# Graph attention layer on one core: head 3 of every odd tile turned by DMA transposes instead of TensorE

## The chip, the cores and the metric

The kernel runs on one core of a Trainium2 chip. The time is the device time of one execution in microseconds (us). Before the change the median of 3 runs is 444.44 us (444.34 to 446.25).

## The reference

The layer normalises `x` (2048 x 256), applies a ReLU and computes one graph attention layer with 4 heads of 256 columns; the heads' mean is added to `x`. What is cut here is the plain set-up of shapes.

```
h   = max(layernorm(x), 0)
ht  = (h @ W) per head                               # 4 x 2048 x 256
src = ht . a_src ;  dst = ht . a_dst                 # 4 x 2048 each
e   = leaky_relu(src[:, :, None] + dst[:, None, :], 0.01) + adj[None]
att = softmax(e, axis=-1)                            # 4 x 2048 x 2048
out = x + mean over heads of (att @ ht)
```

## The kernel before, in words

The 2048 nodes are cut into 16 tiles of 128 rows. A first part (about 75 us) normalises `x`, makes `ht` as a sum of two float16 parts and `src` and `dst`. The main part then goes through tiles `t` = 0 to 15 and heads `h` = 0 to 3. All five engines have an instruction list written out by hand; each list is executed in order, and semaphores are waited for.

For one head of one tile, a row of scores is 2048 long on 128 partitions (`e[:, h, :]`):

- ScalarE (ACT) `leaky(t, h)`, L424: leaky ReLU of `dst_rows` plus the tile's `src`, into `e`.
- VectorE (DVE) `scores(t, h)`, L618: adds the adjacency tile and finds the row maximum.
- ACT `exp(t, h)`, L432: the exponential and its row sum.
- The exponentials are split into two float16 parts (hi and lo) and transposed, because TensorE (PE) needs the source nodes on partitions. The result goes to `wt[:, h]`, one place for each head.
- PE `weighted_sum(t, h)`, L327: 16 blocks x 3 products (hi x hi, hi x lo, lo x hi) = 48 matmuls of 128 x 256 columns into PSUM `f_ps`.
- DVE `output(t, h)`, L657: scales by the inverse row sum and adds to `x_out`.

The transposes are done in two ways. Heads 0, 1 and 2 go by rows: `hi_rows` writes the hi part to `rows16` (ACT L448 for heads 1 and 2, DVE L632 for head 0), `lo_rows` the lo part (DVE L637), and SyncE's (SP) queue issues a DMA transpose for each part (`turn`, L198; `turned` counts their landings). `rows16` has three places, one for each of these heads. Head 3 goes by PE: `transpose_head` (L306) transposes 16 blocks of float32 into the PSUM tile `tp`, ACT `hi_head` (L440) copies two halves out as the hi part and DVE `lo_head` (L625) makes the lo part, both straight into `wt[:, 3]`.

PE's order is: `weighted_sum(t, 0)`, transposes of head 3 of tile t, `weighted_sum(t, 1)`, `(t, 2)`, `(t, 3)`, then the next tile. ACT and DVE work ahead of PE by most of a tile. SP's list for a tile is: turn head 0, store an output tile (L192), turn head 1, load a tile of `x` (L188), turn head 2, load the adjacency tile t+2 (L184). Before it turns a head, SP waits until PE has summed that head of the tile before (`sums_done`). `group(t, half)` numbers the use of `tp` for the semaphores.

Of the kernel before, what the change touches and what calls it, by code (L numbers as in the profile page):

```python
# [12 lines left out]
P = 128  # L13
# [15 lines left out]
def gat_layer(nc, x, adj, W, a, out):  # L29
# [3 lines left out]
    TILES = N // P  # L33
    KC = F // P
    HALF = TILES // 2
    TURNED = 3
    NH = HEADS * TILES
    BANK = 512
    LB = 4
# [1 line left out]
    COLS = LB * P  # L41
    TURN_INC = 2 * 16
    assert HEADS == 4 and KC == 2 and D == F and N == 2048

    ctx = ExitStack()
    with ctx:
        def sb(name, shape, dt):
            return ctx.enter_context(nc.sbuf_tensor(name, shape, dt))

        def sem(name):  # L50
            return ctx.enter_context(nc.semaphore(name))
# [4 lines left out]
        adj_sb = sb("adj_sb", [P, 2, N], F32)  # L56
        e = sb("e", [P, HEADS, N], F32)
        wt = sb("wt", [P, HEADS, 2, TILES, P], F16)
        rows16 = sb("rows16", [P, TURNED, 2, N], F16)
        neg_max = sb("neg_max", [P, HEADS], F32)  # L60
        row_sum = sb("row_sum", [P, 2, HEADS], F32)
        row_inv = sb("row_inv", [P, 2, HEADS], F32)
# [19 lines left out]
        def two_heads(h):  # L82
# [55 lines left out]
        hi_of_group = sem("hi_of_group")  # L138
        lo_of_group = sem("lo_of_group")
        hi_of_rows, lo_of_rows, turned = [  # L140
            [sem(f"{what}{h}") for h in range(TURNED)] for what in ("hi_of_rows", "lo_of_rows", "turned")]
        sums_done = sem("sums_done")
        size_ready = sem("size_ready")
        size_spread = sem("size_spread")
# [20 lines left out]

        def group(t, half):

            return TILES + 2 * t + half

        def half_head(t, part, half):  # L170
            return weights(t, HEADS - 1)[:, part, HALF * half:HALF * (half + 1)].rearrange("p c i -> p (c i)")
# [8 lines left out]
        @block.sync  # L180
        def _(sp):
            def load_adj(t):
                wait(sp, max_done, HEADS * (t - 1))
                sp.dma_start(adj_sb[:, t % 2, :], adj[bass.ts(t, P), :]).then_inc(adj_in[t % 2], 16)  # L184

            def load_x(t):
                wait(sp, out_written[t % 2], 16 * (t // 2))
                sp.dma_start(x_out[:, t % 2, :], x[bass.ts(t, P), :]).then_inc(x_in[t % 2], 16)  # L188

            def store(t):  # L190
                sp.wait_ge(acc_step, HEADS * (t + 1))
                sp.dma_start(out[bass.ts(t, P), :], x_out[:, t % 2, :]).then_inc(out_written[t % 2], 16)  # L192

            def turn(t, h):
                wait(sp, sums_done, heads_before(t - 1, h) + 1)
                for part, halves in enumerate((hi_of_rows, lo_of_rows)):
                    sp.wait_ge(halves[h], t + 1)
                    sp.dma_start_transpose(weights(t, h)[:, part], rows16[:, h, part]).then_inc(turned[h], 16)  # L198

            for tiles in (slice(0, 1), slice(1, LB)):  # L200
                sp.dma_start(x_sb[:, tiles, :], x_t[:, tiles, :]).then_inc(x_batch_in[0] if tiles.start else x_first_in, 16)
            for f in range(KC):
                sp.dma_start(w_sb[:, f, :], W_k[:, f, :]).then_inc(w_in[f], 16)
            for k in range(1, BATCHES):
                sp.dma_start(x_sb[:, LB * k:LB * (k + 1), :], x_t[:, LB * k:LB * (k + 1), :]).then_inc(
                    x_batch_in[k], 16)
            sp.dma_start(a_sb.rearrange("p h s d -> p (h s d)"), a.rearrange("h d o -> o (h d)").to_broadcast(
                [P, HEADS * 2 * D])).then_inc(a_in, 16)
            load_adj(0)
            load_x(0)  # L210
            load_x(1)
            for k in range(BATCHES):
                sp.wait_ge(rows_ready, k + 1)
                sp.dma_start(dst_dram[:, COLS * k:COLS * (k + 1)],
                             rows[HEADS:2 * HEADS, COLS * k:COLS * (k + 1)]).then_inc(dst_stored, 16)
            sp.wait_ge(dst_stored, 16 * BATCHES)
            for h in range(HEADS):
                sp.dma_start(dst_rows[:, h, :], dst_dram[h:h + 1, :].to_broadcast([P, N])).then_inc(dst_spread[h], 16)
            for t in range(TILES):
                turn(t, 0)  # L220
                if t >= 2:
                    store(t - 2)
                turn(t, 1)
                if t >= 2:
                    load_x(t)
                if t == 0:
                    sp.wait_ge(group_in_tp, TILES)
                    load_adj(1)
                turn(t, 2)
                if t + 2 < TILES:  # L230
                    load_adj(t + 2)
            store(TILES - 2)
            store(TILES - 1)
            for u in range(2):
                sp.wait_ge(out_written[u], 16 * (TILES // 2))
# [9 lines left out]
        def _(pe):  # L245
# [68 lines left out]
            def weighted_sum(t, h):  # L314
                if t == 0:
                    pe.wait_ge(src_ready, 1)
                else:
                    pe.wait_ge(acc_step, heads_before(t - 1, h) + 1)
                if h < TURNED:
                    pe.wait_ge(turned[h], TURN_INC * (t + 1))  # L320
                for c in range(TILES):
                    if t == 0 and h == 0:
                        pe.wait_ge(lo_of_group, c + 1)
                    if h == HEADS - 1 and c % HALF == 0:
                        pe.wait_ge(lo_of_group, group(t, c // HALF) + 1)
                    for w_part, ht_part in ((0, 0), (0, 1), (1, 0)):
                        last = pe.matmul(f_ps[:, h, 0:D], weights(t, h)[:, w_part, c, :],  # L327
                                         ht[:, ht_part, c, h * D:(h + 1) * D],
                                         start=(c == 0 and w_part == ht_part == 0),
                                         stop=(c == TILES - 1 and w_part == 1))  # L330
                last.then_inc(sums_done, 1)
# [37 lines left out]
            weighted_sum(0, 3)  # L369
            for t in range(1, TILES):  # L370
                weighted_sum(t, 0)
                transpose_head(t)
                for h in range(1, HEADS):
                    weighted_sum(t, h)

        @block.scalar
        def _(act):
# [36 lines left out]
            def leaky(t, h):  # L414
                if t == 0:
                    act.wait_ge(dst_spread[h], 16)
                    if h == 0:
                        act.wait_ge(src_ready, 1)
                        act.wait_ge(w_split, 1)
                elif h < TURNED:  # L420
                    act.wait_ge(lo_of_rows[h], t)
                else:
                    act.wait_ge(group_in_tp, group(t, 0))
                nc.scalar.activation(e[:, h, :], dst_rows[:, h, :], ACT.Prelu,  # L424
                                     bias=src_col[:, HEADS * t + h:HEADS * t + h + 1],
                                     alpha=SLOPE).then_inc(leaky_done, 1)
# [15 lines left out]

            def hi_rows(t, h):
                act.wait_ge(exp_done, HEADS * t + h + 1)
                wait(act, turned[h], TURN_INC * t)
                if t == 0 and h == 2:
                    act.wait_ge(group_in_tp, TILES)
                nc.scalar.activation(rows16[:, h, 0], e[:, h, :], ACT.Copy, scale=W_SCALE).then_inc(hi_of_rows[h], 1)  # L448

            act.dma_start(a_part[:, :], a.rearrange("h d o -> (h d o)").rearrange("(p q) -> p q", p=P)).then_inc(  # L450
                a_part_in, 16)
# [47 lines left out]
            leaky(1, 0)  # L499
            exp(0, 3)  # L500
            for t in range(1, TILES):
                leaky(t, 1)
                exp(t, 0)
                if t == 1:
                    leaky(t, 2)
                hi_head(t - 1)
                if t > 1:
                    leaky(t, 2)
                exp(t, 1)
                hi_rows(t, 1)  # L510
                leaky(t, 3)
                exp(t, 2)
                hi_rows(t, 2)
                if t + 1 < TILES:
                    leaky(t + 1, 0)
                exp(t, 3)
            hi_head(TILES - 1)

        @block.vector
        def _(dve):  # L520
# [107 lines left out]

            def hi_rows(t, h):
                dve.wait_ge(exp_done, HEADS * t + h + 1)  # L630
                wait(dve, turned[h], TURN_INC * t)
                nc.vector.tensor_scalar(rows16[:, h, 0], e[:, h, :], W_SCALE, None, ALU.mult).then_inc(  # L632
                    hi_of_rows[h], 1)

            def lo_rows(t, h):
                dve.wait_ge(hi_of_rows[h], t + 1)
                nc.vector.scalar_tensor_tensor(rows16[:, h, 1], e[:, h, :], W_SCALE, rows16[:, h, 0], ALU.mult,  # L637
                                               ALU.subtract).then_inc(lo_of_rows[h], 1)

            def invert_sums(t):  # L640
                u = t % 2
# [59 lines left out]
            scores(1, 0)  # L701
            invert_sums(0)
            for t in range(1, TILES):
                scores(t, 1)
                hi_rows(t, 0)
                lo_rows(t, 0)
                lo_head(t - 1)
                if t > 1:
                    output(t - 2, 3)
                scores(t, 2)  # L710
# [7 lines left out]
                invert_sums(t)  # L718
                output(t - 1, 2)
            output(TILES - 2, 3)  # L720
            lo_head(TILES - 1)
            for h in range(HEADS):
                output(TILES - 1, h)

# [21 lines left out]
```

## Time and profile before

| | |
|---|---|
| median of 3 runs | 444.44 us |
| the profiled execution: own time / span | 443.15 / 441.4 us |
| PE matmul busy | 427.3 us, 97% |
| PE weight load busy | 361.3 us, 82% |
| DVE busy | 381.2 us, 86% |
| ACT busy | 378.7 us, 86% |
| DMA transposes | 96, median 4.5 us from issue to landing |
| DMA, all | 80.30 MB, mean 182 GB/s |

The span is the stretch from the first to the last instruction that the profiler records; the execution's own time is a little longer. Durations in the trace are of one execution. A busy PE can be a PE whose matmuls only follow each other in a pipeline, so the chain of waits says more than the busy share.

### The profile page before, as it was taken

What the parts mean: (1) busy time and instruction counts of PE and PEld (TensorE: products, weight loads), DVE (VectorE), ACT (ScalarE), POOL (GpSimd) and SP (SyncE); (2) the same over time, 40 slices, a digit from 0 to 9 for tenths busy, and PEclk for the clock granted to TensorE, in tenths of its full rate; (3) what the DMA queues carried; (4) which work ended last, traced back from release to release, by engine and by line L of the source; (5) the groups of instructions that cost most, each with busy time, mean ns of one, the idle gap of its engine ahead of it and who ended that gap; (6) DMA issues with size and microseconds to landing.
All of it is one profiled execution on the core that took longest, in us unless ns stands there. A gap on an engine that the chain in (4) does not pass through costs nothing.

```text
span 441.4 us, 8608 instructions
## 1 busy us (share of the span) xinstructions
PE 427.3 (97%) x3664; PEld 361.3 (82%) x3664; DVE 381.2 (86%) x436; ACT 378.7 (86%) x311; POOL 0.7 (0%) x6
## 2 busy tenths in 40 slices
PE   8889979799999999999999999999999999999997
PEld 6544425788898989898989898989899898989896
DVE  3997489899999999898989899998999999999620
ACT  6466799899999998989898989898989999898510
POOL 0000000000000000000000000000000000000000
PEclk9999999999999999999999999999999999999999
DMA  8500749999999999999989899989998999995900
GB/s 283 219 0 3 294 136 154 276 180 217 187 223 200 233 187 217 173 228 178 223 172 215 180 221 173 227 156 237 167 214 170 205 191 193 211 192 109 208 8 14
DMA packets 209942, 80.30 MB, mean 182 GB/s; under 512 B 200800, under 2 KB 206944, under 8 KB 207216
## 3 DMA queue, kind: packets, MB, share of 16 engines
q1 hardware_dynamic: 209760, 79.74, 85.3%
q8 instruction: 29, 0.48, 0.4%
q14 instruction: 9, 0.07, 0.1%
q10 hardware_dynamic: 144, 0.01, 0.0%
HBM read 27.27 MB, written 2.13 MB: 67 GB/s over the span
## 4 chain that ended last, share of the span: by engine, by line
PE 81%; DVE 7%; ACT 6%; DMA 3%; SPq 1%; issue 1%; DVEq 0%
PE f_ps L327 70%; PE tp L306 6%; PE tp L294 4%; ACT e L432 2%; DMA wt<-in_x_dram 2%; DVE ht L590 2%; ACT e L424 1%; DMA adj_sb<-in_adj_dram 1%; ACT rows L448 1%; PE f_ps L270 1%; DVE e L618 1%; DVE rows L637 1%; DVE stats L535 1%; ACT ht L412 1%; SPq L198 1%; DVE e L574 1%
## 5 line engine op out<-in xcount | busy, mean ns | idle before, releaser
L327 PE MATMUL f_ps<-ht,wt 128*128 128x256 f16 x3072 | 338.3, 273 | 2.3 <-DVE ht L590 2.3
L327 PEld LDWEIGHTS f_ps<-ht,wt 128*128 128x128 f16 x3072 | 300.5, 98 | 37.4 <-DVE ht L590 2.6
L618 DVE CUSTOM_DVE_ANT_0 e<-e,adj_sb 128x2048 f32<-128x2048 f32 x64 | 146.1, 2283 | 5.3 <-ACT e L424 1.9
L432 ACT ACTIVATE e<-e,neg_max 128x2048 f32<-128x2048 f32 x64 | 127.5, 1992 | 1.1 <-DVE neg_max L618 1.1
L424 ACT ACTIVATE e<-dst_rows,src_col 128x2048 f32<-128x2048 f32 x64 | 127.5, 1993 | 0.6 <-DMA dst_rows<-dst_dram 0.6
L637 DVE SCALAR_TENSOR_TENSOR rows<-e,rows 128x2048 f16<-128x2048 f32 x48 | 110.0, 2291 | 16.9 <-ACT rows L448 16.4
L448 ACT ACTIVATE rows<-e 128x2048 f16<-128x2048 f32 x33 | 63.1, 1912 | 0.9
L440 ACT ACTIVATE wt<-tp 128x1024 f16<-128x1024 f32 x32 | 30.9, 1017 | 22.6 <-PE tp L306 22.6
L294 PE MATMUL tp<-adj_sb,rows 128*128 128x512 f16 x192 | 43.3, 379 | 6.0 <-DVE ht L590 5.2
L625 DVE SCALAR_TENSOR_TENSOR wt<-tp,wt 128x1024 f16<-128x1024 f32 x32 | 37.6, 1216 | 6.1 <-ACT wt L440 6.1
L294 PEld LDWEIGHTS tp<-adj_sb,rows 128*128 128x128 f16 x192 | 17.9, 98 | 30.0 <-DVE ht L590 8.6
L657 DVE SCALAR_TENSOR_TENSOR x_out<-f_ps,row_inv,x_out 128x256 f32<-128x256 f32 x64 | 30.6, 477 | 11.9 <-PE f_ps L327 11.8
L306 PE MATMUL tp<-ident,e 128*128 128x128 f32 x256 | 30.6, 273 | 0.2 <-ACT e L432 0.2
L306 PEld LDWEIGHTS tp<-ident,e 128*128 128x128 f32 x256 | 28.4, 140 | 0.6 <-ACT e L432 0.4
L412 ACT ACTIVATE ht<-tp 128x1024 f16<-128x1024 f32 x16 | 16.3, 1021 | 11.6 <-PE tp L294 11.5
L590 DVE SCALAR_TENSOR_TENSOR ht<-tp,ht 128x1024 f16<-128x1024 f32 x16 | 19.5, 1221 | 7.0 <-ACT ht L412 6.9
L632 DVE TENSOR_SCALAR rows<-e 128x2048 f16<-128x2048 f32 x15 | 18.3, 1222 | 0.0
L432 ACT ACTIVATION_READ_ACCUMULATOR e<-e,neg_max 128x1 f32 x64 | 12.1, 190 | 0.0
L338 PE MATMUL tp<-ident 128*128 128x256 f16 x66 | 9.8, 321 | 1.5 <-POOL ident L241 1.5
L535 DVE BATCH_NORM_STATS2 stats<-wt 128x6 f32<-128x256 f32 x16 | 5.7, 415 | 6.2 <-DMA wt<-in_x_dram 6.2
L338 PEld LDWEIGHTS tp<-ident 128*128 128x128 f16 x66 | 7.5, 116 | 3.3 <-POOL ident L241 1.5
L386 ACT ACTIVATE wt<-wt,shift,rstd 128x256 f32<-128x256 f32 x16 | 8.3, 587 | 0.2 <-DVE shift L553 0.2
(52 smaller groups left out, 69.1 us busy)
## 6 DMA issues: line engine op xcount, KB each, us to landing
adj_sb<-in_adj_dram SPq DMA_DIRECT2D x16, 1024.0 KB, 6.1
dst_rows<-dst_dram SPq DMA_DIRECT2D x4, 1024.0 KB, 8.0
x_out<-in_x_dram SPq DMA_DIRECT2D x16, 128.0 KB, 2.9
out_dram<-x_out SPq DMA_DIRECT2D x16, 128.0 KB, 2.5
wt<-in_x_dram SPq DMA_DIRECT2D x3, 512.0 KB, 8.1
wt<-rows SPq DMA_TRANSPOSE x96, 4.5
e<-in_L_gnn_W_dram SPq DMA_DIRECT2D x2, 512.0 KB, 5.7
rows<-in_L_gnn_a_dram SPq DMA_DIRECT2D x1, 1024.0 KB, 10.8
```

Of the source, the lines that this page charges most:

```text
L294: last = pe.matmul(tp[:, t % 2, BANK * b:BANK * (b + 1)], hT16(batch, y)[:, k, at:at + P], w16[:, z, k, BANK * b:BANK * (b + 1)], start=(y ...
L306: last = pe.transpose(tp[:, g % 2, b * P:(b + 1) * P], e[:, HEADS - 1, c * P:(c + 1) * P], ident[:, :])
L327: last = pe.matmul(f_ps[:, h, 0:D], weights(t, h)[:, w_part, c, :], ht[:, ht_part, c, h * D:(h + 1) * D], start=(c == 0 and w_part == ht_p ...
L424: nc.scalar.activation(e[:, h, :], dst_rows[:, h, :], ACT.Prelu, bias=src_col[:, HEADS * t + h:HEADS * t + h + 1], alpha=SLOPE).then_inc(l ...
L432: nc.scalar.activation(e[:, h, :], e[:, h, :], ACT.Exp, bias=neg_max[:, h:h + 1], scale=-1.0, accum_out=row_sum[:, t % 2, h:h + 1]).then_i ...
L440: nc.scalar.activation(half_head(t, 0, half), tp[:, g % 2, :], ACT.Copy, scale=W_SCALE).then_inc(hi_of_group, 1)
L448: nc.scalar.activation(rows16[:, h, 0], e[:, h, :], ACT.Copy, scale=W_SCALE).then_inc(hi_of_rows[h], 1)
L590: nc.vector.scalar_tensor_tensor(ht[:, 1, t, :], tp[:, t % 2, :], HT_SCALE, ht[:, 0, t, :], ALU.mult, ALU.subtract).then_inc(lo_of_group, 1)
L618: nc.vector.tensor_tensor_reduce(e[:, h, :], e[:, h, :], adj_sb[:, t % 2, :], -1.0, FLT_MAX, ALU.add, ALU.min, neg_max[:, h:h + 1]).then_i ...
L625: nc.vector.scalar_tensor_tensor(half_head(t, 1, half), tp[:, g % 2, :], W_SCALE, half_head(t, 0, half), ALU.mult, ALU.subtract).then_inc( ...
L637: nc.vector.scalar_tensor_tensor(rows16[:, h, 1], e[:, h, :], W_SCALE, rows16[:, h, 0], ALU.mult, ALU.subtract).then_inc(lo_of_rows[h], 1)
L657: nc.vector.scalar_tensor_tensor(x_out[:, u, :], f_ps[:, h, 0:D], row_inv[:, u, h:h + 1], x_out[:, u, :], ALU.mult, ALU.add).then_inc(acc_ ...
```

## The change

Head 3 of tile t goes by rows when t is odd, like heads 0 to 2, and by PE when t is even. `rows16` keeps its three places, but they no longer belong to heads: the heads that go by rows take them in turn, in the order of tiles and heads. The three semaphores of a place are counted with `turn_count`. In an odd tile's successor, ACT does `hi_rows(t-1, 3)` before `leaky(t, 1)` where it did `hi_head(t-1)` after `exp(t, 0)`; DVE does `lo_rows(t-1, 3)` before `scores(t, 1)` where it did `lo_head(t-1)` after `lo_rows(t, 0)`; SP turns head 3 ahead of head 0 of the next tile. PE leaves `transpose_head(t)` out in odd tiles and waits for the two transposes before `weighted_sum(t, 3)`. The rest is renaming.

```
-    TURNED = 3
+    ROW_SLOTS = 3
+    def by_rows(t, h):
+        return h < HEADS - 1 or t % 2 == 1
+    row_heads = [(t, h) for t in range(TILES) for h in range(HEADS) if by_rows(t, h)]
+    def slot(t, h):
+        return row_heads.index((t, h)) % ROW_SLOTS
+    def turn_count(t, h):
+        return row_heads.index((t, h)) // ROW_SLOTS + 1
...
-            return TILES + 2 * t + half
+            return TILES + 2 * sum(not by_rows(s, HEADS - 1) for s in range(t)) + half
...
             def turn(t, h):
                 wait(sp, sums_done, heads_before(t - 1, h) + 1)
                 for part, halves in enumerate((hi_of_rows, lo_of_rows)):
-                    sp.wait_ge(halves[h], t + 1)
-                    sp.dma_start_transpose(weights(t, h)[:, part], rows16[:, h, part]).then_inc(turned[h], 16)
+                    sp.wait_ge(halves[slot(t, h)], turn_count(t, h))
+                    sp.dma_start_transpose(weights(t, h)[:, part], rows16[:, slot(t, h), part]).then_inc(
+                        turned[slot(t, h)], 16)
...
             for t in range(TILES):
+                if t > 0 and by_rows(t - 1, HEADS - 1):
+                    turn(t - 1, HEADS - 1)
                 turn(t, 0)
...
+            if by_rows(TILES - 1, HEADS - 1):
+                turn(TILES - 1, HEADS - 1)
...
(PE)
-                if h < TURNED:
-                    pe.wait_ge(turned[h], TURN_INC * (t + 1))
+                if by_rows(t, h):
+                    pe.wait_ge(turned[slot(t, h)], TURN_INC * turn_count(t, h))
...
                 weighted_sum(t, 0)
-                transpose_head(t)
+                if not by_rows(t, HEADS - 1):
+                    transpose_head(t)
...
(ACT)
-                elif h < TURNED:
-                    act.wait_ge(lo_of_rows[h], t)
+                elif by_rows(t - 1, h):
+                    act.wait_ge(lo_of_rows[slot(t - 1, h)], turn_count(t - 1, h))
                 else:
                     act.wait_ge(group_in_tp, group(t, 0))
...
             def hi_rows(t, h):
                 act.wait_ge(exp_done, HEADS * t + h + 1)
-                wait(act, turned[h], TURN_INC * t)
+                wait(act, turned[slot(t, h)], TURN_INC * (turn_count(t, h) - 1))
...
             for t in range(1, TILES):
+                if by_rows(t - 1, HEADS - 1):
+                    hi_rows(t - 1, HEADS - 1)
                 leaky(t, 1)
                 exp(t, 0)
...
-                hi_head(t - 1)
+                if not by_rows(t - 1, HEADS - 1):
+                    hi_head(t - 1)
...
(DVE)
             for t in range(1, TILES):
+                if by_rows(t - 1, HEADS - 1):
+                    lo_rows(t - 1, HEADS - 1)
                 scores(t, 1)
                 hi_rows(t, 0)
                 lo_rows(t, 0)
-                lo_head(t - 1)
+                if not by_rows(t - 1, HEADS - 1):
+                    lo_head(t - 1)
```

ACT's and DVE's last instructions of head 3 of tile 15 change from `hi_head` and `lo_head` to `hi_rows` and `lo_rows`; DVE's `hi_rows` and `lo_rows` take the rotating place in the same way.

## Rows read from the trace of the kernel before

**Rows 1.** The page, busy tenths and granted clock in 40 slices of the span.
```profile
PE   8889979799999999999999999999999999999997
PEclk9999999999999999999999999999999999999999
```

**Rows 2.** Chain of waits in time order, its last pieces: start us, us, what.
```profile
400.09 20.96 PE f_ps L327 x192
421.05 1.75 PE tp L306 x16
422.80 15.73 PE f_ps L327 x144
```

**Rows 3.** Timeline, tiles 1 and 2: start us, us, engine line op, idle before.
```profile
102.70 0.19 ACT L432 ACTIVATION_READ_ACCUMULATOR e<-e,neg_max 128x1 f32 x1
102.94 1.97 PE L306 MATMUL tp<-ident,e 128*128 128x128 f32 x16 [0.16 <-ACT e L432]
103.53 0.98 SPq L184 DMA_DIRECT2D adj_sb<-in_adj_dram  x1
106.67 1.91 ACT L440 ACTIVATE wt<-tp 128x1024 f16<-128x1024 f32 x2
...
127.88 1.91 ACT L440 ACTIVATE wt<-tp 128x1024 f16<-128x1024 f32 x2
```

**Rows 4.** A steady tile's window: busy of PE, PEld, DVE, ACT, POOL, PEclk, DMA share, GB/s.
```profile
218.44:241.14 22.70, 22.70 (x210) 20.52 (x209) 21.09 (x21) 21.26 (x17) 0.00 (x0) 1.00 0.96 203
```

**Rows 5.** Timeline, ACT around tile 7.
```profile
217.66 1.94 ACT L440 ACTIVATE wt<-tp 128x1024 f16<-128x1024 f32 x2 [1.38 <-PE tp L306]
...
223.50 1.91 ACT L448 ACTIVATE rows<-e 128x2048 f16<-128x2048 f32 x1
...
234.93 0.18 ACT L432 ACTIVATION_READ_ACCUMULATOR e<-e,neg_max 128x1 f32 x1
```

**Rows 6.** Timeline, DVE around tile 7.
```profile
217.80 2.29 DVE L637 SCALAR_TENSOR_TENSOR rows<-e,rows 128x2048 f16<-128x2048 f32 x1
...
220.01 2.35 DVE L625 SCALAR_TENSOR_TENSOR wt<-tp,wt 128x1024 f16<-128x1024 f32 x2
...
237.03 2.29 DVE L618 CUSTOM_DVE_ANT_0 e<-e,adj_sb 128x2048 f32<-128x2048 f32 x1
...
245.37 2.28 DVE L618 CUSTOM_DVE_ANT_0 e<-e,adj_sb 128x2048 f32<-128x2048 f32 x1
```

**Rows 7.** Timeline, SP's queue around tile 7.
```profile
217.84 4.31 SPq L198 DMA_TRANSPOSE wt<-rows  x2
...
231.30 5.49 SPq L198 DMA_TRANSPOSE wt<-rows  x2
236.84 0.58 SPq L184 DMA_DIRECT2D adj_sb<-in_adj_dram  x1
```

**Rows 8.** Landing times: of line L198 alone, and the page's DMA issues (KB, us).
```profile
DMA to landing us min/median/max: 4.3/4.5/7.3
...
adj_sb<-in_adj_dram SPq DMA_DIRECT2D x16, 1024.0 KB, 6.1
out_dram<-x_out SPq DMA_DIRECT2D x16, 128.0 KB, 2.5
```

**Rows 9.** Windows of the DMA's pace, columns as in rows 4.
```profile
71.50:72.50 1.00, 1.00 (x8) 0.60 (x7) 0.71 (x2) 1.00 (x2) 0.00 (x0) 1.00 0.52 9
73.00:75.00 2.00, 2.00 (x21) 1.78 (x20) 1.34 (x2) 2.00 (x2) 0.00 (x0) 1.00 1.28 288
...
216.60:218.60 2.00, 2.00 (x20) 1.96 (x19) 1.97 (x4) 0.94 (x2) 0.00 (x0) 1.00 0.98 401
222.70:223.70 1.00, 1.00 (x11) 0.90 (x10) 1.00 (x2) 0.97 (x3) 0.00 (x0) 1.00 1.14 212
```

**Rows 10.** The page, DMA queues: packets, MB, share of 16 engines.
```profile
q8 instruction: 29, 0.48, 0.4%
```

More of the change, by code:

```diff
@@ L58, in gat_layer @@
         wt = sb("wt", [P, HEADS, 2, TILES, P], F16)
-        rows16 = sb("rows16", [P, TURNED, 2, N], F16)
+        rows16 = sb("rows16", [P, ROW_SLOTS, 2, N], F16)
         neg_max = sb("neg_max", [P, HEADS], F32)
@@ L140, in gat_layer @@
         hi_of_rows, lo_of_rows, turned = [
-            [sem(f"{what}{h}") for h in range(TURNED)] for what in ("hi_of_rows", "lo_of_rows", "turned")]
+            [sem(f"{what}{u}") for u in range(ROW_SLOTS)] for what in ("hi_of_rows", "lo_of_rows", "turned")]
         sums_done = sem("sums_done")
@@ L323, in weighted_sum @@
                         pe.wait_ge(lo_of_group, c + 1)
-                    if h == HEADS - 1 and c % HALF == 0:
+                    if not by_rows(t, h) and c % HALF == 0:
                         pe.wait_ge(lo_of_group, group(t, c // HALF) + 1)
@@ L444, in hi_rows @@
                 act.wait_ge(exp_done, HEADS * t + h + 1)
-                wait(act, turned[h], TURN_INC * t)
+                wait(act, turned[slot(t, h)], TURN_INC * (turn_count(t, h) - 1))
                 if t == 0 and h == 2:
                     act.wait_ge(group_in_tp, TILES)
-                nc.scalar.activation(rows16[:, h, 0], e[:, h, :], ACT.Copy, scale=W_SCALE).then_inc(hi_of_rows[h], 1)
+                nc.scalar.activation(rows16[:, slot(t, h), 0], e[:, h, :], ACT.Copy, scale=W_SCALE).then_inc(
+                    hi_of_rows[slot(t, h)], 1)
             act.dma_start(a_part[:, :], a.rearrange("h d o -> (h d o)").rearrange("(p q) -> p q", p=P)).then_inc(
@@ L516, in _ @@
                 exp(t, 3)
-            hi_head(TILES - 1)
+            if by_rows(TILES - 1, HEADS - 1):
+                hi_rows(TILES - 1, HEADS - 1)
+            else:
+                hi_head(TILES - 1)
         @block.vector
@@ L630, in hi_rows @@
                 dve.wait_ge(exp_done, HEADS * t + h + 1)
-                wait(dve, turned[h], TURN_INC * t)
-                nc.vector.tensor_scalar(rows16[:, h, 0], e[:, h, :], W_SCALE, None, ALU.mult).then_inc(
-                    hi_of_rows[h], 1)
+                wait(dve, turned[slot(t, h)], TURN_INC * (turn_count(t, h) - 1))
+                nc.vector.tensor_scalar(rows16[:, slot(t, h), 0], e[:, h, :], W_SCALE, None, ALU.mult).then_inc(
+                    hi_of_rows[slot(t, h)], 1)
             def lo_rows(t, h):
-                dve.wait_ge(hi_of_rows[h], t + 1)
-                nc.vector.scalar_tensor_tensor(rows16[:, h, 1], e[:, h, :], W_SCALE, rows16[:, h, 0], ALU.mult,
-                                               ALU.subtract).then_inc(lo_of_rows[h], 1)
+                u = slot(t, h)
+                dve.wait_ge(hi_of_rows[u], turn_count(t, h))
+                nc.vector.scalar_tensor_tensor(rows16[:, u, 1], e[:, h, :], W_SCALE, rows16[:, u, 0], ALU.mult,
+                                               ALU.subtract).then_inc(lo_of_rows[u], 1)
             def invert_sums(t):
@@ L720, in _ @@
             output(TILES - 2, 3)
-            lo_head(TILES - 1)
+            if by_rows(TILES - 1, HEADS - 1):
+                lo_rows(TILES - 1, HEADS - 1)
+            else:
+                lo_head(TILES - 1)
             for h in range(HEADS):
```

## The prediction

> **What bounds the kernel now.** I read the slices of the span first. TensorE (PE) is at 9 tenths from the ninth slice to the last but one, at a granted clock of 9 or more, the 2.4 GHz level, so the clock takes nothing [rows 1]. Then the chain of waits in order of time: from 102.94 us to 438.53 us it is PE alone, the same two pieces again and again, 1.75 us for 16 transposes of head 3 and 20.96 us for 192 matmuls, 22.71 us for a tile, and 15.73 us for the last 144 matmuls [rows 2]. A head is 48 matmuls, a third of that last piece: 5.24 us. PE waits for nobody there, and what leaves its queue leaves the time, until something else is late.
>
> Next the reserves. Left to itself ScalarE (ACT) needs 21.21 us for a tile (its first copy of head 3 starts at 106.67 and one tile later at 127.88 us, while it still lagged [rows 3]). Later it waits for PE 1.38 us in each tile [rows 5]. The 16 DMA engines show a share of 0.96 in a steady tile [rows 4]. That share passes 1 in short stretches, up to 1.28, so it counts packets that wait beside each other and is no occupancy; but the DMA is clearly the resource with the least to give, and this change gives it more.
>
> **What is removed.** In the odd tiles (1, 3, ... 15, eight of them) PE no longer transposes head 3: 8 x 1.75 = 14.0 us off PE's queue [rows 2].
>
> **ACT and DVE: exchanged one for one.** In those tiles ACT's copies of head 3 out of PSUM (two together, 1.94 us) give way to one `hi_rows` from SBUF (1.91 us). VectorE's (DVE) two halves of `lo_head` (2.35 us) give way to one `lo_rows` (2.29 us) [rows 5, 6]. So ACT still needs about 21.21 us, and DVE no more than before. PE will need 22.71 and 20.96 in turn, 21.84 on average, and stays the bound by 0.63 us a tile.
>
> The order moves. With tile 7 as the example (odd; in the trace of before its exponential of head 3 ends at 235.11 us [rows 5]): ACT runs `hi_rows(7,3)` at 235.1 to 236.9, `leaky(8,1)` to 238.8, `exp(8,0)` to 240.9, `leaky(8,2)` to 242.8. DVE, which starts nothing else before 237.03, does `lo_rows(7,3)` 237.0 to 239.2, then `scores(8,1)` to 241.4 instead of starting it at 237.03 [rows 6]. ACT asks for that score at 242.8: 1.4 us to spare. `hi_rows(8,0)` and `lo_rows(8,0)` follow until 244.9 and `scores(8,2)` can start at 245.3, where it did (245.37), for the `lo_head` that stood there is gone. I cost this at nothing. If the cover failed, ACT's own reserve is 2 x 0.63 = 1.25 us in two tiles, and only what is above that reaches PE. That `leaky(8,3)` now waits for `lo_rows(7,3)` (239.2) instead of PE's transposes costs nothing: it is asked for near 246.7.
>
> **SP's queue and the new wait.** PE now waits before head 3 of an odd tile for two transposes. In tile 7 PE would finish head 0 at 239.2 as before, skip the transposes, and reach head 3 after two heads, at 239.2 + 10.5 = 249.7. SP issues an adj load at 236.84 for 0.58 us [rows 7], then the first transpose at 237.4 and the second at 239.6, when `lo_rows` is done. Issue to landing was 4.5 us in the median and 7.3 at most [rows 8]: landing at 244.1 to 246.9, 2.8 to 5.6 us early. Queued behind it on SP are both transposes of head 0 of tile 8, a store and head 1. Head 0's rows are ready at 244.9 and PE asks for them at 239.2 + 3 x 5.24 = 254.9. With 4.5 to 7.3 us they land by 252.2 at the latest. The rotating places ask ACT or DVE to wait for the transpose three before: the closest is `hi_rows(8,2)` near 251, behind head 3's landing at 244 to 247. So in isolation each new wait is covered; what isn't covered is the sum on the queue, next.
>
> **The DMA sum over two tiles.** Two tiles held 12 transposes, two adj loads (1.05 MB each) and four small transfers (0.13 MB); they will hold 14 transposes, in 22.71 + 20.96 = 43.67 us. A transpose moves 128 x 2048 x 2 B = 0.524 MB. Fed one by one they ran at 212 GB/s (222.7 to 223.7 us), 2.47 us each; where the engines had fallen behind and found work waiting, at 288 GB/s (73 to 75 us), 1.82 us each [rows 9]. An adj load ran at 401 GB/s, 2.6 us, a small one by that 0.33 us. There are also short halts: 9 GB/s over a whole microsecond at 71.5. Queue 8 shows 29 instruction packets in the span, three in two tiles [rows 9, 10], and I estimate 1.0 us for each. Low end: 14 x 1.82 + 5.2 + 1.3 + 3 = 35.0 us. High end: 14 x 2.47 = 34.6; an adj load at its landing less that of a small one, 6.1 - 2.5 = 3.6 us; a small one at its issue time, 0.6; halts 3: 34.6 + 7.2 + 2.4 + 3 = 47.2 us [rows 8, 9]. PE's 43.67 lies between. SP's issue slots alone: a pair of transposes holds the queue 4.31 to 5.49 us, another transfer 0.58 [rows 7], so 7 pairs and 6 others make 33.7 to 41.9 of 43.67.
>
> I take about 44: a queue that is behind runs nearer to 288 GB/s (that is what "behind" did in rows 9), so it doesn't stay far behind. An excess of 0.3 to 0.7 us in two tiles over 6.5 such pairs, until the adj loads end, is 2 to 4.6 us, against a lead of 2.8 us before PE notices. I write down 1.3 us of waits; the ends of this term are 0 and 20 us (below).
>
> The Trainium skill (Advanced Engine Details and Errata, section X-Bar Transpose (TRN2)) expects 350 to 400 GB/s of DMA transposes. The measured 212 and 288 GB/s are below both, so the measurement decides; by the page a transpose would be 1.3 to 1.5 us, and the DMA could never be the bound.
>
> **The first turn.** At tile 1 ACT isn't ahead yet. `exp(1,3)` ends at 102.89, with `hi_rows` and `lo_rows` behind it (1.9 and 2.3 us) the rows are ready at 107.0 to 107.1, and 4.5 to 7.3 us later is 111.5 to 114.3, while PE (free at 102.78) reaches head 3 at 113.3: 0 to 1.0 us late. One tile on, `exp(2,3)` is due at 102.89 + 21.21 = 124.1, and PE is there at 102.78 + 20.96 = 123.7: 0.4 us. The sum is 0.4 to 1.4, I take 0.7, since the adj load issued at 103.53 stands ahead of these transposes [rows 3].
>
> **The last tile.** Head 3 of tile 15 is transposed by DMA too. `exp(15,3)` and the output that stands before `lo_rows(15,3)` are done about 18 us after PE starts the transposes of tile 14; PE wants head 3 of tile 15 at 33.2 us after. Nothing is added, and the end (one head, one output, a store) is unchanged.
>
> **Sum.** 443.15 us is the profiled execution's own time (span 441.4). 443.15 - 14.0 + 0.7 + 1.3 = 431.15 us. The median of the runs shown lies 1.29 us above it (444.44), so 432.4 us.
>
> **Rivals.**
> (a) *The DMA queue eats part.* Two tiles cost 44.7 to 46 us of DMA instead of 44. Over 6.5 pairs, less 2.8 us of lead, PE waits 3.9 to 12.3 us instead of 1.3: 435 to 443.4 us in the runs. For it: the share of 0.96 and the high end of the sum. Against it: the faster rate when behind. 0.22, nearly all of it below 442.
> (b) *The DMA becomes the bound outright; slower than before.* Place: head 3 of every odd tile, where PE waits for its second transpose. Price: at 47.2 us, 6.5 x (47.2 - 43.67) - 2.8 = 20.1 us of waits instead of 1.3: 444.44 - 14.0 + 0.7 + 20.1 = 451.2 us. It decides from where the waits exceed 13.3 us, a DMA cost of (13.3 + 2.8) / 6.5 + 43.67 = 46.1 us in two tiles. 0.09. The Trainium skill (Perfetto Trace Analysis, section What "DMA-bound" means) says that an issuing sequencer whose track is solid DMA slices is itself the limit; SP's track would be solid under this rival, while by rows 7 the six transposes and three others of a tile filled 14.7 to 18.2 of 22.71 us of it.
> (c) *ACT takes over.* If the new order makes ACT or DVE idle 2 us more than I count in two tiles, 0.75 us in each pair is over the reserve, 5 us in all: 437 us. Against it: the walk above finds 1.4 us to spare. 0.05.
> (d) *It does nothing for the time* because PE's matmuls then wait elsewhere by the same 1.75 us: in the chain of before PE waits for no DMA [rows 2]. 0.03.
>
> **Chances and range.** The forecast (waits of 0 to 4 us, runs between 430.4 and 435) has 0.61. No change that can be told apart is within 0.5%, 2.2 us, of 444.44. Faster: 0.61, 0.19 of (a), 0.05 of (c): 0.85. Same: 0.03 of (a) and 0.03 of (d): 0.06. Slower: 0.09. The range goes from 429.9, a little under the sum without any wait, to 440.
>
> **What would show it.** PE's L306 transposes in 8 groups of 16 instead of 16; two-tile period 43.67 us and PE idle nearly nothing, any idle of PE put down to the DMA of `wt` before head 3 of odd tiles; ACT's wait for PE near 1.3 us in two tiles instead of 2.8; SP's slots closer together. It is wrong if PE shows repeated waits on transposes of more than 0.7 us in two tiles (then (a) or (b)), if ACT's wait for PE is gone while PE waits for `exp` (then (c)), or if landing times grow beyond 10 us.

## The result, and the profile after

The changed kernel takes 456.65 us (median of 4 runs, 453.26 to 457.53) against 444.68 us before (median of 4): a ratio of 1.025, 95% interval 1.020 to 1.031. A repetition on another chip gave 453.71 against 444.54 us, a ratio of 1.022 (1.016 to 1.028). The forecast was 432.4 us, a gain; it became a loss. Executions more than 1.5% above the fastest one of their kernel are left out of the ratios and their intervals. What came true is rival (b), the one that ended on the slower side.

The page of the changed kernel, its slices and queue 1; the rows of before are in [rows 1], and queue 1's share was 85.3% there:

```profile
PE   7999987999799979997999799989997999969997
...
PEclk9899999999899999998999999999999999999999
DMA  8500859999999999999999999999999999999990
...
q1 hardware_dynamic: 243040, 88.13, 96.8%
...
wt<-rows SPq DMA_TRANSPOSE x112, 5.1
```

PE has a dent about every fourth slice where it had none. The DMA row is 9 from the seventh slice to the last but one. A transpose now needs 5.1 us to land where the median was 4.5 [rows 8].

Its waits (who waited for whom: us in total, times, longest us) name the transfer that PE waits for:

```profile
DVE rows L664 <- ACT rows L467: 29.7, 27, 3.5
PEld f_ps L345 <- issue: 21.9, 10, 3.5
PE f_ps L345 <- DMA wt<-rows: 20.6, 11, 3.2
ACT wt L459 <- PE tp L324: 17.6, 7, 3.7
...
ACT rows L467 <- DMA wt<-rows: 12.4, 8, 2.8
```

L345 is the line of the matmuls that was L327, L324 the transposes of L306, L467 ACT's `hi_rows`. The third row had no counterpart before. The last one is ACT waiting for a rotating place to come free, so the places matter too, once the queue is late.

Its chain in order of time (start us, us, what), two tiles of it and the transposes of the tiles after:

```profile
174.95 1.75 PE tp L324 x16
176.70 26.21 PE f_ps L345 x240
202.91 3.12 SPq L211
206.04 0.04 issue
206.08 5.16 DMA wt<-rows
211.24 0.14 issue
211.38 12.31 PE f_ps L345 x96
223.69 1.75 PE tp L324 x16
...
271.97 1.75 PE tp L324 x16
...
317.00 1.75 PE tp L324 x16
...
353.98 10.64 PE f_ps L345 x96
364.62 1.75 PE tp L324 x16
```

In [rows 2] this chain is PE alone. Here it leaves PE after 240 matmuls (heads 1 to 3 of tile 4, 0 and 1 of the odd tile 5) for the issue and landing of tile 5's head 3, and comes back to PE for head 3 and the next head, 96 matmuls; PE did head 2 in between. From 223.69 to 364.62 us are three pairs of tiles, 47.0 us each on average; from 174.95, four, 47.4 us each; single pairs take 45.0 to 48.7 us. In the repetition five pairs from 174.44 us took 46.8 us each, one of them 43.7. PE's own work in a pair is 43.67 us, and the pair took 45.42 us before.

The chain names PE as what released SP's issue at 202.91 us. That would make a ring, PE waiting for SP and SP for PE, but the issue did not need that sum. It needs head 3 of tile 4, which PE had summed at 192.4 us (174.95 + 1.75 + 15.73), and the rows of tile 5's head 3, whose lo part VectorE finished at 197.6 us:

```profile
195.35 2.29 DVE L664 SCALAR_TENSOR_TENSOR rows<-e,rows 128x2048 f16<-128x2048 f32 x1 [0.17 <-ACT rows L467]
...
199.81 0.90 SPq L197 DMA_DIRECT2D adj_sb<-in_adj_dram  x1
200.81 13.83 SPq L211 DMA_TRANSPOSE wt<-rows  x4
```

SP came to it only at 200.81 us, and its first transpose, right behind the adjacency load, held SP for 5.2 us. So the queue was late, not the order of waits.

The last line of the quoted pair holds a second loss. 96 matmuls took 12.31 us, where [rows 2] give 5.24 us for 48, so 10.48. Windows of the changed kernel, columns as in [rows 4]:

```profile
206.00:211.30 5.30, 2.14 (x20) 1.66 (x17) 4.72 (x4) 2.90 (x3) 0.00 (x0) 1.00 1.35 205
213.20:215.20 2.00, 2.00 (x11) 1.44 (x10) 1.93 (x1) 2.00 (x3) 0.00 (x0) 0.50 1.21 218
```

PE was busy 2.14 of 5.30 us, and a little later its granted clock is 0.50, the 1.2 GHz level: 11 matmuls in 2 us where about 18 fit (5.24 us for 48). It does not follow every wait. In this execution PE waited 2.5 us or longer five times; the 96 matmuls behind the waits of 2.5, 3.2 and 2.8 us took 12.31 us, and those behind another wait of 3.2 us took 10.64. No part of the prediction priced this cost. Over the whole span the matmul group shows both losses (busy, mean ns, then idle before and its releasers):

```profile
L345 PE MATMUL f_ps<-ht,wt 128*128 128x256 f16 x3072 | 343.9, 275 | 23.8 <-DMA wt<-rows 20.6 <-DVE ht L616 2.3 <-DVE x_out L684 0.9
```

Before, the same group was busy 338.3 us with 2.3 us idle. So 21.5 us are new waits and 5.6 us are matmuls at the lower clock; less the 14.0 us of removed transposes that is +13.1 us. The spans differ by 455.7 - 441.4 = 14.3 us, and 1.2 us are left, of which 0.6 stand in the start (the first transposes begin at 85.74 instead of 85.15 us). This adds up where PE's time went; it doesn't say that the time would be 5.6 us shorter at the full clock, for what PE saves in its matmuls it may spend in its next wait (see the run with PE's time put back).

### The profile page after: what moved, and what is told of

It is laid out like the page before. It is cut to its first block, busy times and chain, and to the rows that moved or that the text cites. A ratio compares the mean times of both kernels' runs of the same rounds, so it can differ in the third digit from the quotient of the medians.

```text
span 455.7 us, 8344 instructions
## 1 busy us (share of the span) xinstructions
PE 420.6 (92%) x3536; PEld 349.7 (77%) x3536; DVE 380.9 (84%) x428; ACT 378.6 (83%) x303; POOL 0.7 (0%) x6
## 4 chain that ended last, share of the span: by engine, by line
PE 73%; DMA 11%; SPq 6%; ACT 6%; DVE 3%; issue 0%
PE f_ps L345 64%; DMA wt<-rows 9%; SPq L211 6%; PE tp L312 4%; PE tp L324 3%; ACT ht L431 2%; DMA e<-in_L_gnn_W_dram 1%; ACT e L451 1%; ACT e L443 1%; PE f_ps L288 1%; DVE ht L616 1%; PE f_ps L279 1%; ACT rows L467 1%; DVE e L600 1%; DVE e L644 1%; PE tp L356 1%
## 5 line engine op out<-in xcount | busy, mean ns | idle before, releaser
L345 PE MATMUL f_ps<-ht,wt 128*128 128x256 f16 x3072 | 343.9, 275 | 23.8 <-DMA wt<-rows 20.6
L345 PEld LDWEIGHTS f_ps<-ht,wt 128*128 128x128 f16 x3072 | 302.2, 99 | 64.2 <-issue 21.9
L664 DVE SCALAR_TENSOR_TENSOR rows<-e,rows 128x2048 f16<-128x2048 f32 x56 | 128.3, 2291 | 30.4 <-ACT rows L467 29.7
L467 ACT ACTIVATE rows<-e 128x2048 f16<-128x2048 f32 x41 | 78.4, 1911 | 13.3 <-DMA wt<-rows 12.4
L459 ACT ACTIVATE wt<-tp 128x1024 f16<-128x1024 f32 x16 | 15.5, 1019 | 17.6 <-PE tp L324 17.6
L651 DVE SCALAR_TENSOR_TENSOR wt<-tp,wt 128x1024 f16<-128x1024 f32 x16 | 18.8, 1218 | 1.9 <-ACT wt L459 1.8
L324 PE MATMUL tp<-ident,e 128*128 128x128 f32 x128 | 15.3, 273 | 0.0
L324 PEld LDWEIGHTS tp<-ident,e 128*128 128x128 f32 x128 | 14.2, 140 | 0.1
```

Source lines behind the costliest of these rows:

```text
L324: last = pe.transpose(tp[:, g % 2, b * P:(b + 1) * P], e[:, HEADS - 1, c * P:(c + 1) * P], ident[:, :])
L467: nc.scalar.activation(rows16[:, slot(t, h), 0], e[:, h, :], ACT.Copy, scale=W_SCALE).then_inc(hi_of_rows[slot(t, h)], 1)
L664: nc.vector.scalar_tensor_tensor(rows16[:, u, 1], e[:, h, :], W_SCALE, rows16[:, u, 0], ALU.mult, ALU.subtract).then_inc(lo_of_rows[u], 1)
```

## The experiments

Theory 1: the DMA transfers are the bound, two tiles of them cost about 47 us, whatever the lists' order. It has two forms: 1a, one queue limits them and the DMA engines have room; 1b, the engines themselves are full. Theory 2: the order of the lists, the three rotating places above all, costs the time. Each edit is against the changed kernel unless it says otherwise. The queue cost of 47.7 us in the expectations was a first reading; the chain above gives 47.0 to 47.4.

**No loads of the adjacency tiles 2 to 15.** The kernel leaves them out and uses the first two tiles' data instead.

```
-                if t + 2 < TILES:
-                    load_adj(t + 2)
...
-                    dve.wait_ge(adj_in[t % 2], 16 * (t // 2 + 1))
+                    dve.wait_ge(adj_in[t % 2], 16)
```

> The changed kernel without the adjacency loads of tiles 2 to 15: the scores of these tiles use the two tiles that are in already, so that part of the result is left out. Theory 1 (the one DMA queue on SP is the bound: two tiles of transposes and loads take 47.7 us of it): each load took 3.4 to 3.9 us of the queue, two tiles then take 40 to 41 us, under PE's 43.67, so PE is the bound again: 431 to 433 us. Theory 2 (the order of the hand-written lists, above all the three rotating places that make ACT wait 12.4 us, is what costs): the loads have no part in it, 450 us or more.

Measured: 430.04 us (429.2 to 431.28) against 444.86 before, ratio 0.967 (0.963 to 0.971). PE's chain in this kernel is whole again:

```profile
256.12 1.75 PE tp L322 x16
257.87 41.92 PE f_ps L343 x384
299.79 1.75 PE tp L322 x16
301.54 41.92 PE f_ps L343 x384
343.46 1.75 PE tp L322 x16
```

Two tiles take 43.67 us, with the new order, the three places and all 112 transposes in it. Theory 2 is out, and the undisturbed part of the prediction (430.4 us without any wait) came out within 0.4 us.

**Half of each of these loads.** The other half of the data is left out.

```
-                sp.dma_start(adj_sb[:, t % 2, :], adj[bass.ts(t, P), :]).then_inc(adj_in[t % 2], 16)
+                cols = slice(0, N if t < 2 else N // 2)
+                sp.dma_start(adj_sb[:, t % 2, cols], adj[bass.ts(t, P), cols]).then_inc(adj_in[t % 2], 16)
```

> The changed kernel with adjacency loads of tiles 2 to 15 that bring only the first 1024 of the 2048 columns; the other half of the scores uses older data, so that part of the result is left out. Theory 1 (one queue, served in order, is the bound): half of each load's 3.4 to 3.9 us goes, so two tiles fall from 47.7 to about 44 to 44.4 us, PE's 43.67 is just under that, and nearly the whole loss goes: 431 to 436 us. A theory in which a fixed cost of each load counts (its issue, its place in line) and not its length: 445 us or more.

Measured: 434.45 us (432.8 to 435.67) against 445.47, ratio 0.974 (0.972 to 0.977). Pair interval (chain) and PE's remaining wait (waits), of this kernel:

```profile
260.00 1.75 PE tp L325 x16
...
303.67 1.75 PE tp L325 x16
```
```profile
PE f_ps L346 <- DMA wt<-rows: 0.9, 1, 0.9
```

43.67 us a pair again, but for the one pair with that wait. It is the length of the transfers that counts. If a load takes 3.4 to 3.9 us of the queue, the estimate in the expectation, half of it is 1.7 to 1.95 us; two such halves were enough, so the queue had been over PE's pace by less than about 3.9 us in two tiles. That fits the 3.3 to 3.7 us of the chain.

**PE's removed time put back.** In odd tiles PE runs 16 matmuls on the identity where the transposes were.

```
                 if not by_rows(t, HEADS - 1):
                     transpose_head(t)
+                else:
+                    pe.wait_ge(lo_of_group, group(t, 0))
+                    stay_busy(16)
```

> The changed kernel, but in odd tiles PE runs 16 matmuls of 128 x 256 columns on the identity (0.107 us each, 1.75 us together) where its transposes were: the transfers of the changed kernel and PE's work of the kernel before. Theory 1 (the transfers are the bound and PE waits for them): nearly all of it lies in PE's waits, so the time stays at 455 to 459 us. If PE's list counts fully beside the waits: 456.65 + 8 x 1.75 = 470.7 us.

Measured: 453.77 us (452.54 to 456.86). The changed kernel, repeated beside it:

> The changed kernel once more, for a comparison on the same chip with the three above: 453 to 458 us.

Measured: 453.71 us (451.62 to 457.5). 14.0 us of PE work more, and the time is the same to 0.1 us. Waits of the kernel with PE's time put back, then of the repeated changed kernel:

```profile
PE f_ps L345 <- DMA wt<-rows: 7.1, 9, 2.1
```
```profile
PE f_ps L345 <- DMA wt<-rows: 14.8, 10, 3.4
```

PE's waits are 7.7 us shorter, and the matmul group, at a higher mean granted clock (0.996 against 0.985), was busy 341.4 us instead of 343.6. That is 9.9 of the 14.0 us; 0.9 us are in the spans of the two profiled executions (450.7 and 449.8), and the other 3 us are not traced. PE isn't the bound of the changed kernel.

**The loads from a queue of their own.** First from GpSimd, in the changed kernel and in the kernel before:

```
+            for t in range(2, TILES):
+                pool.wait_ge(max_done, HEADS * (t - 1))
+                pool.dma_start(adj_sb[:, t % 2, :], adj[bass.ts(t, P), :]).then_inc(adj_late[t % 2], 16)
```

> The changed kernel with the adjacency loads of tiles 2 to 15 issued by GpSimd, in a queue of their own, everything else as it was. Theory 1a (the transposes are paced by how one queue is fed, 212 GB/s, and everything stands in line behind them; the 16 engines have room beside that): the loads run beside the transposes, two tiles take 14 x 2.5 = 35 us plus four small transfers, PE is the bound: 431 to 435 us. Theory 1b (the 16 engines themselves are full): the bytes are the same, 453 to 457 us.

> The kernel before with the adjacency loads of tiles 2 to 15 issued by GpSimd. PE was the bound and the loads were hidden: 444 to 445 us under every theory; a change of more than 1 us would mean that a load from GpSimd has a cost of its own.

Measured for the changed kernel: 462.07 and 464.66 us (ratio 1.041, 1.035 to 1.047), and two executions at 469.63 and 479.25; for the kernel before: 452.47 us (449.83 to 454.76), against 444.86. The kernel before lost 7.6 us by it, where nothing was expected. Its waits and its chain say where:

```profile
PE f_ps L329 <- DMA wt<-rows: 7.5, 1, 7.5
```
```profile
81.02 13.70 DMA wt<-rows
94.72 0.14 issue
94.85 17.66 PE f_ps L329 x144
112.52 1.75 PE tp L308 x16
114.26 20.96 PE f_ps L329 x192
135.22 1.75 PE tp L308 x16
```

It is one wait in tile 0, for a transpose that landed after 13.7 us, and the 144 matmuls behind it took 17.66 us instead of 15.73: GpSimd issued its first load at 76.73 us, beside the transposes of tile 0's head 2, where SP's list in the kernel before had issued it at 83.22 us, behind them. From 112.52 us on a tile takes 22.71 us as in [rows 2]. Loads from GpSimd thus cost the steady tiles of the kernel before nothing, and the changed kernel, which gained nothing by them, speaks against theory 1a. How much of its own loss is the start isn't known.

Then from ACT's queue, behind `exp(t, 3)`, which waits for the same maxima anyway:

```
+            def load_adj(t):
+                act.wait_ge(max_done, HEADS * (t - 1))
+                act.dma_start(adj_sb[:, t % 2, :], adj[bass.ts(t, P), :]).then_inc(adj_late[t % 2], 16)
...
                 exp(t, 3)
+                if t + 2 < TILES:
+                    load_adj(t + 2)
```

> The changed kernel with the adjacency loads of tiles 2 to 15 issued from ScalarE's own DMA queue, behind exp(t, 3), all bytes as before. It separates what the loads from GpSimd could not, since those cost 8 us even without the change. Theory 1a (the engines have room beside a queue of transposes that moves 212 GB/s): the loads fill the room, 431 to 438 us, with ACT's 0.6 to 0.9 us for each issue inside its reserve or a little above. Theory 1b (transposes and loads take the engines' time in turn, whichever queue they come from): 453 to 458 us. More than 458 us: two queues disturb each other, as GpSimd's did.

Measured: 449.91 and 451.25 us, a ratio of 1.011 (1.007 to 1.014) to the 445.47 beside them, and two executions at 464.24 and 464.42. Neither form of theory 1 named this: 1a said 431 to 438 us, 1b 453 to 458, and more than 458 us was to mean that two queues disturb each other. The first two lie a few us under the changed kernel (453.71 and 456.65) and about 12 us over 1a's range, although about 7 us in two tiles had left SP's queue. A part of the loss can be the one queue's; most of it is not. The profile is of the execution at 464.42 us, so its long waits aren't used here. No kernel before with loads from ACT was run; the nearest to it is the kernel with four tiles by rows, below. Its profile (443.23 us) shows loads from ACT beside the transposes on SP's queue, two stretches of it; then a stretch with a load on SP's queue alone, in the changed kernel:

```profile
210.60:216.60 6.00, 6.00 (x58) 5.39 (x56) 5.45 (x7) 6.00 (x5) 0.00 (x0) 1.00 1.09 266
255.40:262.30 6.90, 6.90 (x65) 6.18 (x64) 6.74 (x8) 6.90 (x5) 0.00 (x0) 1.00 1.08 224
```
```profile
202.00:206.00 4.00, 4.00 (x39) 3.60 (x37) 4.00 (x5) 3.97 (x4) 0.00 (x0) 1.00 0.90 261
```

From two queues they moved 224 to 266 GB/s together, from one queue 261. That is what theory 1b expects: loads and transposes take the same engines' time in turn, from whichever queue. It supports 1b and doesn't prove it, for the changed kernel has no such profile.

**Fewer tiles.** One line, with `t % 4 == 3` (tiles 3, 7, 11, 15), `t % 8 == 7`, `t > 0 and t % 3 == 0`, or `t % 4 == 3 or t == 13`:

```
-        return h < HEADS - 1 or t % 2 == 1
+        return h < HEADS - 1 or t % 4 == 3
```

> Head 3 goes by rows in tiles 3, 7, 11 and 15 alone. Theory 1: two tiles without the extra pair take 42.5 us of the queue, so four tiles with one pair more take 90.1 us; PE needs 89.1 us, and 90.8 before. The queue is the bound by a little in the middle, the last tile is free: 439 to 442 us. Theory 2 (a cost of order in each tile after an odd one, (456.65 - 444.68 + 14) / 8 = 3.2 us each): 444.7 + 4 x 1.5 = 450.7 us.

> Head 3 goes by rows in tiles 7 and 15 alone. The queue has room (eight tiles with one pair more take 175.5 us of it, PE needs 179.9), so each skipped block of transposes is worth its 1.75 us: 444.7 - 3.5 = 441.2 us, 440 to 442.

> Head 3 goes by rows in tiles 3, 6, 9, 12 and 15. Theory 1: a tile without the extra pair takes 21.3 us of the queue, so three tiles with one pair of 5.05 take 69.0 us, PE needs 66.4, and 68.1 before. Between tile 3 and tile 12 the queue is the bound by 2.6 us in three tiles, 3 x 2.6 = 7.7, less a lead of 2.8 us: 444.7 - 8.75 + 4.9 = 440.9 us, 439.5 to 443. If the loss were by extra pairs and not by their density, five pairs at (456.65 - 444.68) / 8 = 1.5 us each would give 452 us.

> Head 3 goes by rows in tiles 3, 7, 11, 13 and 15. After tile 13 no adjacency load is left (3.4 to 3.9 us each), so two tiles cost about 40 us of the queue there. Theory 1: 1.75 us under the 439.2 us of the kernel with tiles 3, 7, 11 and 15: 437 to 438.5 us.

> Tiles 3, 7, 11 and 15 by rows, with the adjacency loads from ScalarE's queue. PE is the bound with the loads in SP's queue (439.2 us). Theory 1a: no change or up to 1 us less. Theory 1b: the same. If a load from a second queue has a cost of its own in the transposes: 441 us or more.

| tiles by rows | measured, us | before beside it | ratio, 95% |
|---|---|---|---|
| 7, 15 | 442.39 | 444.54 | 0.993 (0.991 to 0.996) |
| 3, 7, 11, 15 | 439.19 | 444.86 | 0.986 (0.982 to 0.991) |
| 3, 6, 9, 12, 15 | 439.84 | 444.54 | 0.990 (0.987 to 0.993) |
| 3, 7, 11, 13, 15 | 439.3 | 445.47 | 0.987 (0.983 to 0.990) |
| 3, 7, 11, 15, loads from ACT | 443.46 | 445.47 | 0.994 (0.992 to 0.997) |
| eight odd tiles | 456.65 | 444.68 | 1.025 (1.020 to 1.031) |

The row with loads from ACT has 12 executions, two of them (447.5 and 447.83 us) not in its ratio. The same edit gains 1.4% in four tiles and loses 2.5% in eight; the order of the code around each such tile is identical. Two expectations were missed by a little: 442.39 us for tiles 7 and 15 (440 to 442 expected) and 439.3 us with tile 13 (437 to 438.5 expected), whose profile has one wait of PE of 3.0 us for a transpose; so tile 13 gave nothing, and the queue wasn't free there. In the kernel with tiles 7 and 15 the chain shows tile 7's share of the gain, 43.67 us for two tiles (219.92 to 263.59):

```profile
197.22 1.75 PE tp L324 x16
198.96 20.96 PE f_ps L345 x192
219.92 1.75 PE tp L324 x16
221.67 41.92 PE f_ps L345 x384
263.59 1.75 PE tp L324 x16
```

But the medians differ by 2.2 us and not 3.5, and the profile with tiles 7 and 15 has its first transposes of head 3 at 88.92 us instead of 85.15. That is start-up, and its windows 0 to 30 and 60 to 90 us name what differs:

```profile
0.00:30.00 30.00, 24.49 (x134) 15.02 (x135) 20.26 (x65) 15.41 (x27) 0.70 (x6) 0.94 0.51 185
...
60.00:90.00 30.00, 25.30 (x161) 16.02 (x159) 25.55 (x23) 28.42 (x23) 0.00 (x0) 0.94 0.81 175
```

The granted clock averages 0.94 in both, where the profile of before has 1.00; 0.06 of 60 us is 0.8% of the span, a mean clock of 0.992. It is no property of the kernel: the dips come and go between executions, also of the kernel before. Of the executions of before that were taken beside these, two had a mean clock of 1.000 over the whole span and took 443.39 and 443.46 us; five had 0.992 and took 444.94 to 446.37. With tiles 7 and 15 the one at 1.000 took 439.66 us and the six at 0.992 took 441.84 to 442.97. At equal clock the gain is 3.8 and 3.0 us (medians), around the 3.5 forecast; the plain medians say 2.2 because fewer executions of before had both dips. For tiles 3, 7, 11 and 15 both comparisons give 5.8 us of the 7.0 removed. What decides whether an execution has the dips is open.

Loads from ACT in the four-tile kernel cost about 3.5 us (ratio 0.994 against 0.986), and PE waited 4.1 us in all for transposes, where the profile with the loads on SP's queue shows no such wait; so the second queue has a price of its own here.

## Why the prediction was wrong, step by step

*What bounds the kernel before; what is removed.* Right. Without the loads every pair of tiles is 1.75 us shorter and the kernel 14.8 us faster, against 14.0 forecast.

*ACT and DVE exchanged one for one, the new order free.* Right as long as the queue is on time, by the kernel without loads: in its chain two tiles are 43.67 us of PE.

*Each wait in isolation covered by 2.8 to 5.6 us.* The arithmetic was right for one pair behind an idle queue. It used landing times of a queue that was never full. Tile 5's rows were ready at 197.6 us and its second transpose landed at 211.2 us, 13.6 us later, where 4.5 to 7.3 us were allowed.

*The first turn.* Forecast 0.4 to 1.4 us, taken as 0.7. The first wait, in tile 1, was 2.5 us (2.3 in the repetition).

*The last tile.* Right: the chain ends with 288 matmuls in 31.61 us without a wait.

*The DMA sum over two tiles: the step that failed.* The ends were 35.0 and 47.2 us and the pairs took 46.8 to 47.4 us on average, the upper end itself. The value taken was "about 44", on the ground that a queue that is behind runs near 288 GB/s. The windows show where that pace occurs and where not, here in the changed kernel (columns as in [rows 4]):

```profile
254.40:256.00 1.60, 1.60 (x17) 1.43 (x16) 1.60 (x3) 1.60 (x2) 0.00 (x0) 1.00 1.88 158
256.90:258.50 1.60, 0.00 (x0) 0.00 (x0) 1.60 (x2) 0.73 (x2) 0.00 (x0) 1.00 1.28 289
259.00:262.00 3.00, 2.34 (x15) 1.82 (x16) 0.91 (x3) 2.39 (x2) 0.00 (x0) 0.74 1.14 219
```

and SP's queue in that time, four transposes without a gap:

```profile
249.01 13.21 SPq L211 DMA_TRANSPOSE wt<-rows  x4
```

289 GB/s follows a slow stretch (158 GB/s) and was seen for 1.6 us. Then, with the queue issuing one transpose right behind the other, the pace is 219 GB/s, 2.39 us a transpose. In [rows 9] the order is the same, 9 GB/s at 71.5 us right ahead of 288 at 73. A burst after a halt was taken for the pace of a standing queue, and that put the likely value 3 us a pair under the high end. With 14 x 2.39 = 33.5 us and the other terms at their high values the sum is 46.1 us; with them at their low values it would be 43.0, so those terms were near their high ends too. That SP's first transpose behind a load took 5.2 us where 2.4 is usual fits the high value of a load (3.6 us); halts and small transfers weren't measured one by one. With 3.5 us a pair in place of 0.3, rival (b)'s own sum gives 451.2 us.

*The rest of the miss.* From 451.2 to 453.7 or 456.65 us two things are candidates, and no run parts them. The lead of 2.8 us that (b) takes off before PE notices a late queue wasn't there: PE waited 2.5 us in tile 1 already and 2.4 us in tile 3. And 5.6 us of PE's time went to the lower clock, priced nowhere; but 14 us of PE work put back changed nothing in the time, so it isn't shown that these 5.6 us did.

*The rivals.* (b) named place and mechanism and carried 0.09. Its condition (46.1 us in two tiles) was met. For (a), the share of 0.96 [rows 4] was a true warning: the slack in the DMA of before was about one pair of transposes for every three to four tiles, by the table of tiles. (c) and (d) didn't occur. As for the Trainium skill's sign of an issue-bound queue (Perfetto Trace Analysis, section What "DMA-bound" means), an issuing track of solid slices: SP's track had stretches like the one above, yet with the loads moved off it the kernel took 450 us at best and not 431 to 438, so the track alone didn't tell which of the two limits was met.

## What to carry to other kernels

Before work is moved from the bound engine to the DMA, add up the transfers of one full period at their slowest sustained pace and compare the sum with the new, shorter period; a pace seen in a short burst is no pace of a full queue. If the sum is near the period, move a part of the work: here head 3 of every fourth tile gained 1.4%, and of every second tile lost 2.5%. Leaving out an unrelated load of the same queue tells in one run whether the DMA is the bound. Compare executions at the same mean granted clock where a gain is as small as the start-up's dips.

## What the runs showed of the hardware

- A full queue of transposes moved 205 to 219 GB/s in the windows above; 288 and 289 GB/s came for 1.6 to 2 us right after a slow stretch.
- A plain load of 1 MB and transposes moved 261 GB/s together from one queue, and 224 to 266 GB/s from two.
- In the kernel before, adjacency loads issued by GpSimd cost one wait of 7.5 us, for a transpose that took 13.7 us to land beside the first of them; its steady tiles kept their 22.71 us. Why that one took so long was not followed up.
- Three of five waits of PE of 2.5 us or more were followed by a granted clock of 0.50 (12.31 against 10.48 us for 96 matmuls); one of 3.2 us was not (10.64 us).
- The start-up has up to two dips of the granted clock, which come and go between executions of the same kernel; before, 443.4 us without them and 444.94 to 446.37 at a mean clock of 0.992.
